# An image-tower block on one core: the edge stage's last token group and the moments of the feed-forward stage, rearranged

## The chip, the cores and the metric

The program runs on one core of a Trainium2 chip (trn2). The metric is the device time of one execution in microseconds (us); lower is better. Its five engines run side by side and meet through semaphores: PE (TensorE, matmuls), DVE (VectorE), ACT (ScalarE), POOL (GpSimd) and SP (SyncE, which here only issues DMAs).

## What is computed

Sixteen images of 3 x 256 x 256 are made gray, filtered with two Scharr kernels, and the two absolute edge maps are averaged. Each image row is then a token of 256 channels. A state-space layer (a long convolution over the 256 rows, written as FFTs in the reference) and a gated feed-forward layer with quantized weights and activations follow, each behind a layer norm and with a residual sum:

```python
h = _L0_tok_ref(x, L0_tok_scharr)                    # gray, Scharr, |.|, mean of the two
h = h + _L0_attn_ref(_layernorm(h), gamma, beta, LR, LI, CR, CI, D)
h = h + _L0_ffn_ref(_layernorm(h), w_gate, w_up, w_down)

gate = jax.nn.silu(_bitlinear(x, w_gate))            # inside _L0_ffn_ref
up = _bitlinear(x, w_up)
return _bitlinear(gate * up, w_down)                 # each _bitlinear quantizes its input per token to 127 steps
```

## The kernel before

The tokens lie in `h`, 128 rows on the partitions, 32 tiles (16 images x 2 halves) of 256 columns. There are four stages, and in all of them the order of an engine's work is the order in which the code is written: each engine runs its own list, and waits on semaphores.

**Edge stage.** It goes over 16 units of two tiles. ACT, DVE make the gray image (`red`, `to_gray`), ACT and POOL split it into a high and a low half-precision part (`high_gray`, `low_gray`), PE multiplies with banded matrices (`edges`), and DVE adds the two absolute maps into `h` (`edge_sum`). One row of each tile at the seam between the two halves is computed apart, written to HBM (`seam_rows`) and brought into `h` by a small DMA that ACT issues (`patch`). Behind it the units are taken in groups (`GROUPS`): DVE takes the moments of a group (`token_stats`, L1424), POOL makes scale and shift of them in a chain of eight small instructions (`token_chain`), for the last group DVE does (`token_scales`, L1438 to L1445). With these each unit becomes a normalized token: two scalings into `z32`, a cast `zhi` and the remainder `zlo`. For 14 units ACT does the first two (`token`, L842 and L846) and POOL the remainder (`low_part`, L628), through a ring of three buffers in `z32`; units 11 and 15 are done by DVE alone (`token`, L1456 to L1462), in the fourth buffer.

**Convolution stage.** It starts with the first matmul of `near(0)` (L1101) when all tokens are there, and goes over 16 groups of 16 channels: PE multiplies with Toeplitz blocks that SP loads from HBM (`load_toeplitz`), ACT evicts (`evict`), PE transposes back (`natural`), and DVE adds the result to `h` (`add_conv`, L1524). POOL adds state sums and a bias (L688, L694). ACT rounds the three weight matrices between evictions.

**Feed-forward stage.** It goes over the 32 tiles in four groups of eight. For a group DVE takes the moments (`stats`, L1538, 256 columns each), POOL makes mean and deviation (`deviations`), ACT subtracts the mean (`centre`, L969), DVE takes the largest of each tile (`largest`, L1545) and the input scales (`token_scales_of`), POOL the scales of the gate (`group_scales`). These pieces stand between the steps of the group before. A tile's step: ACT quantizes (`x_quantize`, L926), PE transposes (L1149), ACT evicts (`x_back`, L934), PE multiplies with the gate and up weights (`gate_up`, L1160), ACT applies silu (L946), DVE multiplies gate and up and takes the largest (`product`, L1607 and L1611), POOL quantizes (`quantize`, L743), a DMA transposes, PE multiplies with the down weights (`down`, L1179, five tiles behind), ACT scales (`y_scale`, L955), POOL adds to `h` (`add_down`, L759) and SP stores. Products go through a ring of four buffers. The first four tiles of the stage are prepared by DVE alone (`prepare_first`), in between the last addition of the convolution and the first product.

Of the kernel before, what the change touches and what calls it, by code (L numbers as in the profile page):

```python
# [9 lines left out]
def build_vit_block(nc, x, scharr, gamma, beta, lam_re, lam_im, c_re, c_im, d_skip, w_gate, w_up, w_down, out):  # L10
# [9 lines left out]
    P = 128  # L20
# [28 lines left out]
    STATS_AT = {7: ((0, 0),), 8: ((0, 1),), 9: ((1, 0),), 10: ((1, 1),), 13: ((2, 0), (2, 1)), 15: ((3, 0), (3, 1))}  # L49
    CHAIN_AT = {8: 0, 10: 1, 13: 2}  # L50
# [18 lines left out]
    PIECES_0 = (4, 4, 3, 4, 0, 2, 3, 4)  # L69
    PIECES_1 = (4, 0, 0, 1, 1, 3, 3, 3)  # L70
    PIECES = (2, 0, 0, 1, 1, 3, 3, 3)
    CENTRE_0 = {1: (4, 8), 4: (8, 12), 5: (12, 16)}
    CENTRE = {2: (8, 11), 3: (11, 14), 4: (14, 16)}
# [11 lines left out]
    with ctx:  # L85
# [33 lines left out]
        chain_bank = bank[4]  # L119
        gray_bank = bank[4].rearrange("p (b w) -> p b w", b=2)  # L120
        slot32 = [toe[:, i * BLOCKS:(i + 1) * BLOCKS] for i in range(TS - 1)] + [gray_b[:, :]]
# [83 lines left out]
        fst = sb("fst", [P, GT, 6], fp32)  # L205
        fmv = sb("fmv", [P, GT], fp32)
        fam = sb("fam", [P, GT], fp32)
        fr = sb("fr", [P, 5, GT], fp32)
        xr = sb("xr", [P, GT], fp32)
        fri = sb("fri", [P, GT], i32)  # L210
        nmean = sb("nmean", [P, GT], fp32)
# [25 lines left out]
        s_seamd = sem("s_seamd")  # L237
        s_patch = [sem(f"s_patch{i}") for i in range(NG_A)]
# [59 lines left out]
        s_fst = sem("s_fst")  # L298
        s_mean = sem("s_mean")
# [52 lines left out]
        def moment_steps(stats, mean, v, t, factor, shift):  # L352


            me, se, mo, so = (stats[:, :, i] for i in (1, 2, 4, 5))
            nc.vector.tensor_tensor(v, se, so, op=ALU.add)
            yield nc.vector.tensor_tensor(t, me, mo, op=ALU.add)
            nc.vector.tensor_scalar(mean, t, 0.5, None, ALU.mult)
            nc.vector.tensor_scalar(v, v, factor / H, shift, ALU.mult, ALU.add)
            yield nc.vector.scalar_tensor_tensor(out=t, in0=t, scalar=-0.5, in1=me, op0=ALU.mult, op1=ALU.add)  # L360
            yield nc.vector.tensor_tensor(t, t, t, op=ALU.mult)
            yield nc.vector.scalar_tensor_tensor(out=v, in0=t, scalar=factor, in1=v, op0=ALU.mult, op1=ALU.add)
# [24 lines left out]
        def _(sp):  # L387
# [78 lines left out]
            for i in range(TS - 2):  # L466
                load_toeplitz(i)
# [1235 lines left out]
```

## Time and profile before

| | us |
|---|---|
| median of 3 runs | 299.31 (299.11 to 299.37) |
| the profiled execution, its own time | 299.12 |
| its span, first to last instruction | 297.3 |
| busy: PE, DVE, ACT, POOL | 231.3, 226.4, 175.2, 195.0 |
| mean granted TensorE clock, as a share of full speed | 0.948 |

All stretches below are counted in us from the start of the span. Edge stage: 0 to 100.1. Convolution: 100.1 to 165.3, the end of PE's last transposition. Preparation: 165.3 to 176.4, the first product of DVE. Then four groups of eight products, beginning at 176.4, 209.4, 238.5 and 266.6; the last product's largest is taken by 288.6, and the rest is the end of the last tiles. Durations of neighbouring instructions overlap by some hundredths where they are pipelined.

### The profile page before, as it was taken

To read this page: it belongs to the slowest core of one execution; us is meant where nothing else is said; L and a number is where in the kernel's file an instruction comes from. 1 tells how busy PE (TensorE), PEld (TensorE's weight loads), DVE (VectorE), ACT (ScalarE), POOL (GpSimd) and SP (SyncE) were. 2 spreads that over 40 slices of the span, in tenths; PEclk is the share of its full clock that TensorE was granted. 3 is DMA by queue.
4 is the path that set the end of the run, shared out by engine and by line. 5 is a ranking of instruction groups with operands and counts; after the bars stand their busy time and mean duration, and the time that the engine had idled before them with its cause. 6 is when DMAs were issued, how large, how long until landed. Compare 5 with 4: busy or idle time off the path is not lost.

```text
span 297.3 us, 5452 instructions
## 1 busy us (share of the span) xinstructions
PE 231.3 (78%) x1840; PEld 133.9 (45%) x1840; DVE 226.4 (76%) x407; ACT 175.2 (59%) x291; POOL 195.0 (66%) x322
## 2 busy tenths in 40 slices
PE   0599969899913599798888276489699778979974
PEld 0144425344401376575677123246356444646642
DVE  4759999997855767465452889789879978979992
ACT  5535444489548614929384346576687479657740
POOL 7551842479888899965680013866786788587771
PEclk9999999999986599999999869959979999999999
DMA  6989937370099999999953000334427452645767
GB/s 209 261 229 298 300 112 214 113 243 1 36 218 218 328 217 219 208 220 217 195 96 74 0 0 1 71 71 70 108 42 172 107 107 64 149 106 121 155 154 206
DMA packets 80234, 44.07 MB, mean 148 GB/s; under 512 B 44621, under 2 KB 79821, under 8 KB 80207
## 3 DMA queue, kind: packets, MB, share of 16 engines
q1 hardware_dynamic: 80200, 43.74, 64.4%
q8 instruction: 12, 0.20, 0.3%
q14 instruction: 12, 0.10, 0.1%
q10 hardware_dynamic: 10, 0.03, 0.0%
HBM read 29.31 MB, written 4.49 MB: 114 GB/s over the span
## 4 chain that ended last, share of the span: by engine, by line
DVE 30%; POOL 24%; issue 17%; PE 11%; ACT 7%; SPq 6%; DMA 4%; POOLq 0%; ACTq 0%; DVEq 0%
POOL toe L743 6%; PE psum L1101 4%; DVE z L1474 4%; POOL h L759 3%; DVE ptm L1611 3%; POOL zlo L628 3%; DMA img<-in_x_dram 3%; DVE psum L1397 3%; POOL fr L539 3%; DVE st L1424 2%; DVE toe L1607 2%; DVE gray_b L1402 2%; DVE h L1410 2%; POOL nr L539 2%; PE psum L1115 2%
## 5 line engine op out<-in xcount | busy, mean ns | idle before, releaser
L1013 PE MATMUL psum<-mixed,bparts 128*128 128x512 f16 x288 | 66.3, 389 | 14.6 <-POOL mixed L622 10.9
L1013 PEld LDWEIGHTS psum<-mixed,bparts 128*128 128x128 f16 x288 | 28.0, 99 | 50.8 <-issue 19.7
L743 POOL TENSOR_SCALAR toe<-toe,ptm 128x1024 f16<-128x1024 f32 x31 | 34.7, 1121 | 21.4 <-DVE ptm L1623 19.4
L946 ACT ACTIVATE raw<-psum,gsc 128x1024 f32<-128x1024 f32 x32 | 35.5, 1110 | 18.4 <-POOL gsc L736 8.1
L1607 DVE TENSOR_TENSOR toe<-psum,raw 128x1024 f32<-128x1024 f32 x30 | 36.6, 1219 | 10.3 <-ACT raw L946 8.9
L1160 PE MATMUL psum<-wgT,mixed 128*128 128x512 bf16 x128 | 35.6, 403 | 10.7 <-ACT mixed L934 10.6
L1611 DVE TENSOR_REDUCE ptm<-toe 128x1 f32<-128x1024 f32 x30 | 36.4, 1212 | 0.5
L1524 DVE SCALAR_TENSOR_TENSOR h<-psum,ksc,h 128x512 f32<-128x512 f32 x16 | 14.6, 912 | 28.6 <-PE psum L1115 24.3
L1160 PE MATMUL psum<-wuT,mixed 128*128 128x512 bf16 x128 | 35.5, 403 | 0.0
L622 POOL TENSOR_TENSOR mixed<-gray_b,mixed 128x512 f16<-128x512 f32 x16 | 18.1, 1133 | 24.3 <-ACT mixed L816 24.2
L1179 PE MATMUL psum<-wdT,toe 128*128 128x256 f16 x256 | 34.1, 277 | 0.0
L1101 PE MATMUL psum<-toe,zhi 128*32 128x128 f16 x448 | 26.6, 325 | 6.1 <-POOL zlo L628 6.1
L694 POOL TENSOR_TENSOR h<-h,bias 128x512 f32<-128x512 f32 x16 | 28.8, 1841 | 0.0
L1101 PEld LDWEIGHTS psum<-toe,zhi 128*32 128x32 f16 x448 | 23.6, 235 | 10.1 <-POOL zlo L628 7.0
L1179 PEld LDWEIGHTS psum<-wdT,toe 128*128 128x128 f16 x256 | 25.5, 100 | 3.0
L816 ACT ACTIVATE mixed<-gray_b 128x512 f16<-128x512 f32 x16 | 10.1, 630 | 23.2 <-DVE gray_b L1402 23.2
L1160 PEld LDWEIGHTS psum<-wgT,mixed 128*128 128x128 bf16 x128 | 12.0, 102 | 22.9 <-ACT mixed L934 13.8
L1101 PE MATMUL psum<-toe,zlo 128*32 128x128 f16 x224 | 22.1, 319 | 0.0
L1160 PEld LDWEIGHTS psum<-wuT,mixed 128*128 128x128 bf16 x128 | 13.2, 103 | 17.0 <-issue 2.7
L926 ACT ACTIVATE mixed<-img,xsc 128x256 f16<-128x256 f32 x32 | 16.2, 507 | 7.1 <-DVE xsc L1554 7.1
L759 POOL TENSOR_TENSOR h<-h,mixed 128x256 f32<-128x256 f32 x28 | 20.0, 726 | 0.5
L842 ACT ACTIVATE z<-h,nr 128x256 f32<-128x256 f32 x28 | 15.1, 587 | 8.0 <-POOL zlo L628 8.0
(229 smaller groups left out, 491.2 us busy)
## 6 DMA issues: line engine op xcount, KB each, us to landing
img<-in_x_dram SPq DMA_DIRECT2D x16, 768.0 KB, 6.5
toe<-filters SPq DMA_DIRECT2D x14, 512.0 KB, 9.7
out_dram<-h SPq DMA_DIRECT2D x32, 128.0 KB, 2.0
toe<-filters SPq DMA_DIRECT2D x14, 256.0 KB, 10.1
raw<-in_L_ffn_w_gate_dram SPq DMA_DIRECT2D x1, 1024.0 KB, 7.3
img<-in_L_ffn_w_up_dram SPq DMA_DIRECT2D x1, 1024.0 KB, 12.0
img<-in_L_ffn_w_down_dram SPq DMA_DIRECT2D x1, 1024.0 KB, 14.7
gray_b<-filters SPq DMA_DIRECT2D x2, 512.0 KB, 10.5
```

The costliest lines, as they stand in the source:

```text
L622: pool.tensor_tensor(gparts[:, u % PS, 1, :, 1:H + 1], gray[:, u % GS], gparts[:, u % PS, 0, :, 1:H + 1], op=ALU.subtract).then_inc(s_glo, 1)
L694: pool.tensor_tensor(h[:, t, ch], h[:, t, ch], bias[:, s:s + 1, ch].broadcast_to((P, B, UC)), op=ALU.add).then_inc(s_hb, 1)
L743: pool.tensor_scalar(pq[:, n % QR, :], prod[:, n % PR, :], ptm[:, 2, n % TR:n % TR + 1], HMAGIC, op0=ALU.mult, op1=ALU.add).then_inc(s_pq, 1)
L759: pool.tensor_tensor(h[:, n, :], h[:, n, :], ysb[:, n % YR, :], op=ALU.add).then_inc(s_out, 1)
L926: nc.scalar.activation(xq[:, c % 2:c % 2 + 1, :], cen_slots(r + c // GT, c % GT, 1), ACT.Copy, bias=HMAGIC, scale=xsc[:, bass.ds(n, 1)]).t ...
L946: nc.scalar.activation(gate[:, c % 2].rearrange("p (j n) -> p j n", j=2), psum[:, 0:2, :], ACT.Silu, scale=gsc[:, 0, bass.ds(n, 1)]).then_ ...
L1013: last = T.matmul(dst, bparts[:, bp, 3 * o + dx, :], gparts[:, u % PS, gp, :, dx:dx + H], start=(dx + i == 0), stop=(dx + i == 4))
L1101: last = T.matmul(psum[32 * j:32 * j + NT, 4 + g % 2, P * q:P * q + P], z[:, 0:NT, g * CG + c], blocks[:, c // CR, :, c % CR, e], start=(k ...
L1160: last = T.matmul(bank[b0 + j], xT[:, c % 2, k, :], w[:, k, IC // 2 * j:IC // 2 * (j + 1)], start=(k == 0), stop=(k == KC - 1))
L1179: last = T.matmul(dst, pT[:, c % QR, o, :], wdT[:, o, :], start=False, stop=(o == IC - 1))
L1607: V.tensor_tensor(prod[:, n % PR].rearrange("p (j n) -> p j n", j=2), psum[:, 2 + 2 * (n % 2):4 + 2 * (n % 2), :], gate[:, n % 2].rearrang ...
L1611: V.tensor_reduce(ptm[:, 0, n % TR:n % TR + 1], prod[:, n % PR, :], axis=AX.X, op=ALU.max, apply_absolute_value=True).then_inc(s_am, 1)
```

## The change

It has two parts, and the moves that make room for them.

Edge stage: the last two token groups become one of four units, 12 to 15, with one chain, on DVE. The seam row of units 14 and 15 is no longer patched by a DMA at the end: the small DMA brings it into a spare piece of `toe` ahead (`load_row`, behind step 12), and DVE copies it to `h` on one partition (`seam_copy`). DVE takes the tokens of units 14 and 15, through a PSUM bank and not `z32`; ACT has units 0 to 13, and its ring has four buffers. POOL's third chain moves behind the remainders of tokens 3 to 5. SP loads the up and down weights ahead of the filters and not between the Toeplitz blocks.

Feed-forward stage: the moments of columns 0 to 175 of all tiles are taken in the convolution behind groups 10 to 13 (`head_stats`: two tiles in one instruction, 352 columns), and only those of the last 80 columns behind it (`tail_stats`, two tiles, 160 columns); POOL joins the two. The last group of channels is added for the first four tiles alone, and for the others later. POOL and not DVE makes the deviation of the first four tiles, and those of groups 0 and 1 before the loop; those of groups 2 and 3 stand at step 5 of the group two ahead. PE transposes the next tile ahead of the gate matmul, and ACT evicts and quantizes ahead of silu. The centring of a group is spread over steps 0, 2, 4 and 5 of the group before, two tiles each (step 1 has four more in the first).

```diff
-    GROUPS = ((0, 4), (4, 8), (8, 12), (12, 14), (14, 16))
+    GROUPS = ((0, 4), (4, 8), (8, 12), (12, 16))
-    NG_P = 4
+    NG_P = 3
+    ROW_UNITS = (14, 15)
-    DVE_TOKENS = (11, 15)
+    DVE_TOKENS = (14, 15)
-    ZR = UG - 1
+    ZR = UG
+    HEADS_AT = {10: (0, 3), 11: (3, 7), 12: (7, 12), 13: (12, 16)}
+    CA = CG * (min(HEADS_AT) + 1)
+    CB = H - CA
+    STATS_IN = ({1: (0, 2), 2: (2, 4)}, {0: (0, 2), 2: (2, 4)})
+    LARGEST_IN = ({3: 0, 4: 1, 5: 2, 6: 3}, {1: 0, 3: 1, 5: 2, 6: 3})
+    SCALES_IN = 6
...
-            load_weights(0)
+            for i in range(3):
+                load_weights(i)
             sp.wait_ge(s_kpair, 1)
             sp.dma_start(filters.rearrange("p l c e -> p (l c e)"), kpair.rearrange("p l c e -> p (l c e)")).then_inc(s_kd, 16)
...
-            for i in range(TS - 2):
-                load_toeplitz(i)
-            for i in (1, 2):
-                load_weights(i)
-            for i in (TS - 2, TS - 1):
+            for i in range(TS):
                 load_toeplitz(i)
...
             low_part(5)
-            token_chain(3)
+            token_chain(2)
+            for i in range(6, 10):
+                low_part(i)
...
+            def spread(r, cols, centred):
...
+                tt(d, head_mean, tail_mean, ALU.subtract)
+                if centred:
+                    ts(t, d, -CA / H, None, ALU.mult)
+                    pool.tensor_tensor(nmean[:, r % 2, cols], t, tail_mean, op=ALU.subtract).then_inc(s_mean, 1)
+                tt(v, head_m2, tail_m2, ALU.add)
+                tt(d, d, d, ALU.mult)
...
+                tt(y, v, half_power[:, cols], ALU.pow)
...
+            first_deviations()
             deviations(0)
+            deviations(1)
+            group_scales(0)
             for n in range(NT + 1):
                 if n > LAG:
                     add_down(n - LAG - 1)
                 r, c = divmod(n, GT)
-                if r == 0 and c == 3:
-                    group_scales(0)
-                if r < NT // GT - 1:
-                    if c == (1 if r else 4):
-                        deviations(r + 1)
-                    if c == 7:
-                        group_scales(r + 1)
+                if r < NT // GT - 2 and c == 5:
+                    deviations(r + 2)
+                if r < NT // GT - 1 and c == 7:
+                    group_scales(r + 1)
...
             def step(r, c, tiles_left=True, centred=None):
+                first = r == 0 and c == 1
                 if from_start(r, c, LAG + 1):
                     y_scale(r, c - LAG - 1)
+                if tiles_left:
+                    x_back(r, c)
+                if tiles_left and GT * r + c < NT - 1:
+                    x_quantize(r, c + 1)
+                if centred is not None and first:
+                    centre(r, *centred)
                 if from_start(r, c, 1) and (tiles_left or c == 0):
                     silu(r, c - 1)
-                if tiles_left:
-                    x_back(r, c)
-                if tiles_left and not (isinstance(r, int) and GT * r + c == NT - 1):
-                    x_quantize(r, c + 1)
-                if centred is not None:
+                if centred is not None and not first:
                     centre(r, *centred)
...
             edge_sum(NU - 1)
-            token(0)
-            for half in range(2):
-                token_stats(NG_A - 1, half)
+            seam_copy(1)
+            token_stats(NG_A - 1, 1)
             token_scales(NG_A - 1)
-            token(1)
+            for i in range(len(DVE_TOKENS)):
+                token(i)
             state_products(0)
...
+                if g < NG - 1:
+                    add_tiles(g, slice(0, NT)).then_inc(s_cadd, 1)
+                if g in HEADS_AT:
+                    head_stats(*HEADS_AT[g])
...
-                for i in range(FIRST):
-                    ins = V.bn_stats(fst[:, i, :], h[:, i, :])
-                link(ins)
...
+                link(add_tiles(NG - 1, cols))
+                for i in range(FIRST // 2):
+                    ins = tail_stats(i)
+                ins.then_inc(s_fst0, 1)
...
-                for ins in moments:
-                    link(ins)
-                for ins in rsqrt_steps(v, y, fri[:, cols], t):
-                    link(ins)
-                link(V.tensor_tensor(an, fam[:, cols], y, op=ALU.mult))
+                add_tiles(NG - 1, slice(FIRST, NT)).then_inc(s_cadd, 1)
+                dve.wait_ge(s_cadd, NG)
+                for i in range(FIRST // 2, GT // 2):
+                    stats(0, i)
+                dve.wait_ge(s_dev, 1)
+                link(V.tensor_tensor(an, fam[:, cols], fr[:, 0, 3, cols], op=ALU.mult))
...
+                for i in range(GT // 2):
+                    stats(1, i)
+                for i in range(FIRST, GT, 2):
+                    largest(0, i)
+                last_scales(0)
```

How the lists move is shown at three places: of before and of the change apart.

DVE at the end of the edge stage, from the edge sum of unit 15 on (st: moments of a group; z, zhi, zlo: a unit's token). Before:

```order
L1413 TENSOR_REDUCE h<-psum 128x512
L1456 TENSOR_SCALAR z<-h,nr 128x256 x2
L1460 CAST zhi<-z 128x512
L1462 TENSOR_TENSOR zlo<-z,zhi 128x512
L1424 BN_STATS st<-h 128x6 x2
L1438 TENSOR_SCALAR psum<-st 128x4
```

Now:

```order
L1429 COPY h<-toe 1x512
L1420 TENSOR_REDUCE h<-psum 128x512
L1429 COPY h<-toe 1x512
L1441 BN_STATS st<-h 128x6 x2
L1455 TENSOR_SCALAR psum<-st 128x8
```

The token of unit 11 is gone from between the last edge sum and the last moments, and two one-partition copies of the seam row stand around that edge sum; the chain is over eight tiles, not four. Both of DVE's tokens come behind the chain.

PE, one step of the feed-forward loop (ident: the transposition of x; wgT, wuT: gate and up; wdT: down). Before:

```order
L1160 MATMUL psum<-wgT,mixed 128x512 x4
L1160 MATMUL psum<-wuT,mixed 128x512 x4
L1145 REGISTER_ALU
L1149 MATMUL psum<-ident,mixed 128x128 x2
L1175 REGISTER_ALU
L1177 MATMUL psum<-wd_sum,one 128x256
L1179 MATMUL psum<-wdT,toe 128x256 x8
```

Now:

```order
L1151 REGISTER_ALU
L1155 MATMUL psum<-ident,mixed 128x128 x2
L1168 MATMUL psum<-wgT,mixed 128x512 x4
L1168 MATMUL psum<-wuT,mixed 128x512 x4
L1183 REGISTER_ALU
L1185 MATMUL psum<-wd_sum,one 128x256
L1187 MATMUL psum<-wdT,toe 128x256 x8
```

The transposition for the next tile now stands ahead of the gate matmul of the tile before it.

POOL in the first group of the feed-forward loop, up to the gate's scales of group 1 (toe<-toe,ptm: the two quantizations of a pair; ysc: their down scales; h<-h,mixed: add_down; gsc: the gate's scales). Before, from the end of the deviation of group 1 on:

```order
L539 TENSOR_TENSOR fr<-fr 128x8
L743 TENSOR_SCALAR toe<-toe,ptm 128x1024 x2
L753 TENSOR_TENSOR ptm<-ptm,gsc 128x2
L755 TENSOR_SCALAR ysc<-ptm,wq 128x2
L759 TENSOR_TENSOR h<-h,mixed 128x256
L743 TENSOR_SCALAR toe<-toe,ptm 128x1024 x2
L753 TENSOR_TENSOR ptm<-ptm,gsc 128x2
L755 TENSOR_SCALAR ysc<-ptm,wq 128x2
L759 TENSOR_TENSOR h<-h,mixed 128x256
L539 TENSOR_TENSOR fr<-fam,fr 128x8
L536 TENSOR_SCALAR fr<-fr 128x8
L734 TENSOR_SCALAR gsc<-fr,wq 128x8
```

Now, from the end of the deviation of group 2 on:

```order
L525 TENSOR_SCALAR fr<-fr 128x8
L528 TENSOR_TENSOR fr<-fr 128x8
L763 TENSOR_TENSOR h<-h,mixed 128x256
L747 TENSOR_SCALAR toe<-toe,ptm 128x1024 x2
L757 TENSOR_TENSOR ptm<-ptm,gsc 128x2
L759 TENSOR_SCALAR ysc<-ptm,wq 128x2
L763 TENSOR_TENSOR h<-h,mixed 128x256
L528 TENSOR_TENSOR fr<-fam,fr 128x8
L525 TENSOR_SCALAR fr<-fr 128x8
L738 TENSOR_SCALAR gsc<-fr,wq 128x8
L739 TENSOR_SCALAR gsc<-fr,wq 128x8
L740 TENSOR_SCALAR gsc<-fr,wq 128x8
```

The deviation that stands in this group is now that of the group two ahead, and one pair of quantizations lies between it and the gate's scales of the next group where two pairs did.

## Rows read from the trace of the kernel before

**Rows 1.** Windows view, preparation and the four groups: us, busy (x instructions) of each engine, PEclk, DMA share, GB/s

```profile
165.30:176.40 11.10, 4.18 (x12) 1.49 (x12) 10.15 (x44) 2.62 (x6) 0.00 (x0) 0.69 0.00 0
176.40:209.40 33.00, 24.81 (x135) 13.22 (x136) 28.99 (x53) 21.61 (x44) 20.64 (x52) 0.90 0.27 48
209.40:238.50 29.10, 24.84 (x152) 14.44 (x150) 25.54 (x40) 20.20 (x40) 21.96 (x43) 0.94 0.50 109
238.50:266.60 28.10, 23.75 (x152) 13.99 (x152) 23.89 (x31) 20.54 (x41) 22.10 (x43) 1.00 0.52 113
266.60:288.60 22.00, 20.76 (x140) 13.02 (x140) 20.66 (x25) 15.70 (x28) 16.64 (x25) 1.00 0.62 134
```

**Rows 2.** Timeline, edge stage's end, DVE: start, us, engine, line, instruction [idle before <- releaser]

```profile
70.65 0.69 DVE L1402 SCALAR_TENSOR_TENSOR gray_b<-img,psum 128x512 f32<-128x512 f32 x1
...
82.91 1.22 DVE L1413 TENSOR_REDUCE h<-psum 128x512 f32<-128x1024 f32 x1 [0.38 <-PE psum L1013]
...
84.81 0.43 DVE L1460 CAST zhi<-z 128x512 f16<-128x512 f32 x1
...
91.93 1.31 DVE L1424 BATCH_NORM_STATS2 st<-h 128x6 f32<-128x512 f32 x2 [5.96 <-DMA h<-seam_rows]
...
95.54 0.16 DVE L1445 TENSOR_TENSOR nr<-psum,nr 128x4 f32<-128x4 f32 x1
...
96.92 1.42 DVE L1460 CAST zhi<-z 128x512 f16<-128x512 f32 x1
98.38 0.69 DVE L1462 TENSOR_TENSOR zlo<-z,zhi 128x512 f16<-128x512 f32 x1
```

**Rows 3.** Timeline, the same stretch, ACT and its DMA queue (ACTq)

```profile
76.44 0.63 ACT L846 ACTIVATE zhi<-z 128x512 f16<-128x512 f32 x1
...
84.86 0.20 ACTq L802 DMA_DIRECT2D h<-seam_rows  x1
90.14 1.09 ACT L842 ACTIVATE z<-h,nr 128x256 f32<-128x256 f32 x2 [4.71 <-POOL zlo L628]
...
91.80 1.08 ACT L842 ACTIVATE z<-h,nr 128x256 f32<-128x256 f32 x2
```

**Rows 4.** Timeline, the same stretch, POOL

```profile
74.98 0.20 POOL L536 TENSOR_SCALAR nr<-st 128x8 f32<-128x8 f32 x1 [0.86 <-DVE st L1424]
...
79.14 3.39 POOL L628 TENSOR_TENSOR zlo<-z,zhi 128x512 f16<-128x512 f32 x3
```

**Rows 5.** Timeline, PE, the first matmul of the convolution

```profile
100.14 0.41 PE L1101 MATMUL psum<-toe,zhi 128*32 128x128 f16 x4 [6.11 <-POOL zlo L628]
```

**Rows 6.** The page's slices (40 of 7.43 us): what the DMA engines moved

```profile
GB/s 209 261 229 298 300 112 214 113 243 1 36 218 218 328 217 219 208 220 217 195 96 74 0 0 1 71 71 70 108 42 172 107 107 64 149 106 121 155 154 206
```

**Rows 7.** Timeline, DVE: an addition of the convolution, and the first moments behind it

```profile
161.58 0.75 DVE L1524 SCALAR_TENSOR_TENSOR h<-psum,ksc,h 128x512 f32<-128x512 f32 x1 [2.13 <-PE psum L1115]
...
166.14 1.41 DVE L1560 BATCH_NORM_STATS2 fst<-h 128x6 f32<-128x256 f32 x4
```

**Rows 8.** Timeline, first group, POOL: deviation, quantizing a pair, add_down, gate's scales

```profile
190.25 0.21 POOL L539 TENSOR_TENSOR fr<-fst 128x8 f32<-128x8 f32 x1
...
195.40 2.35 POOL L743 TENSOR_SCALAR toe<-toe,ptm 128x1024 f16<-128x1024 f32 x2
...
198.49 0.73 POOL L759 TENSOR_TENSOR h<-h,mixed 128x256 f32<-128x256 f32 x1
...
206.00 0.20 POOL L539 TENSOR_TENSOR fr<-fam,fr 128x8 f32<-128x8 f32 x1
```

**Rows 9.** Timeline, first group, ACT: centring of four tiles, and a silu

```profile
191.15 1.70 ACT L969 ACTIVATE img<-h,nmean 128x256 f32<-128x256 f32 x4 [3.69 <-POOL nmean L713]
...
207.69 1.11 ACT L946 ACTIVATE raw<-psum,gsc 128x1024 f32<-128x1024 f32 x1 [1.54 <-POOL gsc L736]
```

**Rows 10.** Timeline, first group, PE: the gate matmuls of a tile behind a wait

```profile
194.18 1.89 PE L1160 MATMUL psum<-wgT,mixed 128*128 128x512 bf16 x4 [3.13 <-ACT mixed L934]
```

**Rows 11.** Waits view, 238.5 to 266.6, DVE: total, times, longest, in us

```profile
DVE toe L1607 <- ACT raw L946: 2.4, 3, 1.8
```

More of the change, by code:

```diff
@@ L2 @@
 from contextlib import ExitStack
-from itertools import chain, islice
 import concourse.bass as bass
@@ L350, in from_start @@
             return not isinstance(g, int) or GT * g + c >= lag
[L352 to L362, printed above, removed]
-        def rsqrt_steps(v, y, yi, t):
-            yield nc.vector.tensor_scalar(yi, v.bitcast(i32), -0.5, 1597463007.0, ALU.mult, ALU.add)
-            src = yi.bitcast(fp32)
-            for _ in range(3):
-                yield nc.vector.tensor_tensor(t, src, src, op=ALU.mult)
-                yield nc.vector.scalar_tensor_tensor(out=t, in0=t, scalar=-0.5, in1=v, op0=ALU.mult, op1=ALU.mult)
-                yield nc.vector.scalar_tensor_tensor(out=y, in0=t, scalar=1.5, in1=src, op0=ALU.add, op1=ALU.mult)
-                src = y
         def tokens_of(u):
@@ L669, in _ @@
             pool.wait_ge(s_zero, 4)
-            for i in range(6, len(ACT_TOKENS)):
+            for i in range(10, len(ACT_TOKENS)):
                 low_part(i)
@@ L881, in _ @@
             patch(3)
-            for i in range(6, 9):
-                token(i)
-            patch(4)
-            for i in range(9, len(ACT_TOKENS)):
+            for i in range(6, len(ACT_TOKENS)):
                 token(i)
@@ L1114, in natural @@
                 for q in range(CG // 4):
[L1115 removed]
+                    last = T.matmul(natural_bank(g)[:, P * q:P * q + P], ybuf[:, g % 2, P * q:P * q + P], ident32[:, :],
                                     is_transpose=True, start=False, stop=True, skip_group_check=True)
@@ L1154, in gate_up @@
                 pe.wait_ge(s_xTs, n + 1)
+                if not from_start(r, c, 2) and c == 1:
+                    pe.wait_ge(s_cadd, NG)
                 for w, b0, freed, done, slots in ((wgT, 0, s_silu, s_gate, 1), (wuT, 2 + 2 * (c % 2), s_prod, s_up, 2)):
@@ L1422, in token_stats @@
                         dve.wait_ge(s_nrp, g - 1)
+                if half and b > ROW_UNITS[0]:
+                    dve.wait_ge(s_rowc, len(ROW_UNITS))
                 for i in range(count // 2 * half, count // 2 * (half + 1)):
@@ L1558, in prepare_first @@
                 cols = slice(0, FIRST)
[L1559 to L1566 removed]
+                link(add_tiles(NG - 1, cols))
+                for i in range(FIRST // 2):
+                    ins = tail_stats(i)
+                ins.then_inc(s_fst0, 1)
+                dve.wait_ge(s_fst0, 1)
+                mean, d, an = (fmv[:, i, :] for i in range(3))
+                link(V.tensor_tensor(d, head_m[:, cols, 1], tail_m[:, cols, 1], op=ALU.subtract))
+                link(V.scalar_tensor_tensor(out=mean, in0=d, scalar=CA / H, in1=tail_m[:, cols, 1], op0=ALU.mult, op1=ALU.add))
                 for i in range(0, FIRST, 2):
                     for k in range(i, i + 2):
[L1569 removed]
+                        ins = V.tensor_scalar(cen[:, k, :], h[:, k, :], fmv[:, 0, k:k + 1], None, ALU.subtract)
                     link(ins)
```

179 lines of the change are left out of this document (93 added, 86 removed).

## The prediction

> **What bounds the kernel now.** I read the stages first, in the windows view [rows 1], then each stage's end in the timeline. In the preparation DVE is busy 10.15 of 11.10 us. The next three groups take 33.00, 29.10 and 28.10 us for eight tiles, with DVE busy 28.99, 25.54 and 23.89: DVE is the bound there, with waits of 3.6 to 4.2 us a group on top. The fourth takes 22.00, with PE and DVE both busy 20.7: 2.75 a tile, the pace of PE.
>
> The edge stage ends otherwise. DVE takes its last edge sum at 82.91, a token behind it by 85.97, and then stands idle 5.96 us for the row DMA that ACT issued at 84.86; it lands at 91.93 [rows 2, 3]. Moments (1.31), the chain (to 95.70) and the token of unit 15 (to 99.07) follow one after the other. ACT waits too, 4.71 us up to 90.14, for a ring buffer that POOL frees late, since POOL, behind three remainders from 79.14 on, makes its fourth chain and clears Toeplitz slots first [rows 3, 4]. PE has waited 6.11 us at the convolution's first matmul, at 100.14 [rows 5]: two chains end there at nearly the same time, and both must get shorter.
>
> **The change part by part.** The sum is made against the profiled execution's own 299.12 us; the median is 299.31, so .19 is added at the end.
>
> *A, edge tail.* ACT's side: POOL's third chain takes 4.16 (74.98 to 79.14) and now stands behind the remainder of token 5, whose cast ends at 77.07; remainder 1.13, so the chain runs 78.25 to 82.45 [rows 3, 4]. ACT's period is 1.66 a token [rows 3]; the six tokens of units 8 to 13 end at 92.4, and the last remainder at 93.55. POOL's clears (between the tenth and eleventh remainder) fit, since remainders at 1.13 run faster than tokens at 1.66. DVE's side: last edge sum until 84.13, a copy of 512 elements on one partition (no such row; between .35, half an f32 pass of .69, and .69: I take .6, nearest to the full pass), moments 1.31, chain 2.46 as in the rows (93.24 to 95.70): 88.5. Then two tokens. Such a token took 1.9 when POOL was quiet (84.05 to 85.97, cast .43) and 3.37 when POOL subtracted beside it (95.70 to 99.07, cast 1.42) [rows 2]. Now the operand lies in PSUM. The gray sum with a PSUM operand took .69 at 70.65 while POOL worked [rows 2]; I take .75 + .7 + .75 = 2.2 a token, which gives 92.9 to 93.0. First moments of the last group still wait for a row DMA, that of units 12 and 13, issued at 76.5 as before. But the weights' 2 MB are on the queues now: their buffers are free after the last gray sum, 71.4, and at 328 to 200 GB/s [rows 6] they take 6.4 to 10.5 us, until 77.8 to 81.9. The moments stand at 80.15 in DVE's list. If the DMA takes 7.07, as the row under a full queue did, DVE stalls 3.4; if it passes at once, nothing. I take .5, since it need not wait beyond the weights' end; both ends stay in the range. With .5 DVE ends at 93.5. Convolution starts at 93.6 and not 100.1: **−6.5**.
>
> The Trainium skill (DMA: Bandwidth & Descriptors, Queues, rings and completion order) says that each DMA engine takes turns between queue rows packet by packet, so that a small transfer on ACT's queue should not stand behind SP's weights. By it the stall is nothing and the sum stays; by the measured 7.07 us alone DVE would end at 96.4 and the sum be 2.8 less. The row speaks against the page, which is why the upper end is kept.
>
> *B, head moments.* Sixteen instructions of 352 columns behind additions 10 to 13, in numbers 3, 4, 5 and 4. Between the price of 256 columns (1.41/4 = .35) and of 512 (1.31/2 = .66) [rows 2, 7] I take .45: 1.4 to 2.3 us a group. DVE waits 2.13 before an addition [rows 7], so nothing shows; at .66 about 2.2 would overflow in all. The Toeplitz loads start some 2 us later, behind the weights, but have no weights between them: **0**.
>
> *C, preparation.* DVE's 24 moment steps for the first four tiles fall to a few; the first gate scales are now made on POOL in a deviation of 5.15 [rows 8]. Counted from the end of the last transposition: first four tiles added and their tail moments .27 each, 1.1; deviation 5.15; three small instructions to the mean .5: 6.75. ACT now takes four centres (1.70) ahead of the first silu (1.11) [rows 9], so the first product stands at 9.75 and not 11.1: **−1.3**. If POOL is later than that, nothing is won.
>
> *D, group 0.* DVE's first four products with their extras take about 12.15 (eight passes of 1.22, four tail moments of .27, one largest of .69, scales). Then POOL works in a row: a pair (3.1, 195.40 to 198.49), the deviation of two groups ahead 5.15, an add .73, a pair 3.1, an add .73, the gate's scales 1.7 (206.00 to 207.69) [rows 8, 9]: 14.5. Silu 1.11: the ninth product at 27.9 instead of 33.0, **−5.1**. DVE's own work would be 25.0 (its 23.89 of group 2, and four tail moments): POOL sets the end, a new wait of about 2.
>
> *E, group 1.* The same chain has one add more, 15.15, behind 12.1 of DVE; silu 1.11 and .6 for gate matmuls at the low clock after the wait (1.89 for four [rows 10]): 29.0 against 29.10, **−.1**. The wait for POOL's scales eats what DVE wins.
>
> *F, group 2.* No deviation stands there any more, so the waits of 2.4 on ACT's silu [rows 11] go but for the one at the end: DVE busy stays at 23.89, 28.10 becomes 25.7: **−2.4**. *G, group 3 and the end* are PE's pace: **0**.
>
> Sum −6.5 −1.3 −5.1 −.1 −2.4 = −15.4; 283.7 for the profiled execution, 283.9 for the median.
>
> **The rivals.**
> *R1, POOL does not bind at the two group ends.* The groups then fall to DVE's own work and the usual silu wait, 25.0 + 1.2 = 26.2 against 27.9 and 29.0: 4.5 less, **279.4**. For it: POOL is busy only 65% of the first group. Against it: in rows 9 the silu waited 1.54 for just these scales, and POOL's list puts the deviation ahead of them.
>
> *R2, the edge gain is partly given back.* The row DMA stands behind the weights (stall 3.4) and DVE's tokens take the noisy 3.37: 88.5 + 3.4 + 6.75 = 98.7 instead of 93.6, **289.1**. For it: both prices are in rows 2 and 3. Against: the PSUM operand's .69 beside POOL, and the weights ending before 81.9.
>
> The Trainium skill (VectorE: DVE Perf Modes, Why PSUM operands drop a tier) says that an fp32 operand in PSUM takes away the mode that uses both SBUF ports. By it a token from PSUM costs its full passes always and never the 1.42 of the cast; R2 would be left with the stall alone, 286.7. No row here shows such a cast, so R2 keeps both.
>
> *R3, slower: TensorE stays at its low level.* The granted clock is .90 in the first group and .94 in the second [rows 1], and the gate matmuls behind a 3.13 wait ran at the 1.2 GHz level, .47 each [rows 10]. If POOL's new waits at the group ends keep PE there, a tile costs 5.5 (twice 2.75). All of group 1 so: 44.0 against 29.0, 298.9, which is the point from which it decides; half of group 2 as well, 4 × 2.3: **308.1**. Against it: PE got its clock back after every such wait of before, and 1.00 stands in both later groups.
>
> *R4, the head moments do not hide.* They cost what 512 columns do and overflow by 2.2: **286.1**.
>
> **How the numbers follow.** Forecast .53; R1 .15, since the chain behind D and E, priced from rows throughout, would have to be over 2 us shorter; R2 .20, since its two causes have rows; R4 .05; R3 .07, of which .02 about the same and .05 slower. About .6 us, .2%, is what a measurement here can tell from no change. That makes .93 faster, .02 same, .05 slower. The range goes from 278.5 (a little below R1) to 291.5 (R2, with the gain of C missing, 1.3, and half that of F, 1.2); R3 and the lowest part of R1 are left out.
>
> **What would show it.** Right: first matmul of the convolution near 93.6; DVE's list without a wait for the row of 5.96 and with two tokens of about 2.2; no addition of groups 11 to 14 later than PE's transposition; first product 9.75 after the last transposition; groups of 27.9, 29.0, 25.7 and 22, and the ninth and seventeenth products waiting for silu, silu for POOL's scales, with POOL busy without a gap before them. Wrong: a stall at the first moments of the last group or tokens of 3.4 (R2); groups of 26 at POOL idle (R1); a granted clock under .8 in groups 1 and 2 (R3); additions late behind head moments (R4).

## The result, and the profile after

| | before | changed |
|---|---|---|
| median | 299.21 (298.80 to 299.37, 4 runs) | 285.24 (284.26 to 286.80, 4 runs) |
| ratio to before, 95% interval | | 0.954 (0.9489 to 0.9591) |
| the profiled execution, own time and span | 299.12, 297.3 | 286.01, 284.2 |
| a second series, beside other variants | 299.02 | 284.61 (284.10 to 285.90, 6 runs), 0.9532 (0.9502 to 0.9562) |

The change makes the kernel 14.0 us faster; 283.9 was forecast, 1.3 us too low and well inside the range. The windows view of the kernel after has the stages of [rows 1]: convolution, preparation, the four groups (the last up to the last product's largest). Columns are stretch, us, then busy time of PE, PEld, DVE, ACT and POOL with the number of instructions, PEclk, DMA share, GB/s.

```profile
94.56:159.82 65.26, 57.92 (x912) 44.17 (x912) 43.31 (x55) 35.43 (x29) 46.89 (x26) 0.97 0.97 180
159.82:171.03 11.21, 5.43 (x23) 2.49 (x24) 10.36 (x38) 5.62 (x15) 6.24 (x22) 0.70 0.01 2
171.03:199.39 28.36, 21.84 (x120) 11.40 (x119) 24.12 (x39) 19.37 (x38) 22.07 (x55) 0.94 0.35 56
199.39:227.49 28.10, 23.76 (x160) 14.49 (x157) 23.52 (x33) 20.28 (x41) 22.02 (x43) 1.00 0.53 113
227.49:253.37 25.88, 24.35 (x149) 14.35 (x150) 22.88 (x32) 19.48 (x38) 17.45 (x30) 0.93 0.57 122
253.37:275.55 22.18, 21.03 (x143) 13.12 (x141) 20.82 (x25) 14.67 (x26) 17.18 (x25) 1.00 0.63 134
```

The same kernel was profiled again in the second series. Its windows, from the preparation to the third group:

```profile
159.26:170.58 11.32, 5.60 (x24) 2.52 (x24) 10.47 (x38) 5.49 (x14) 6.19 (x22) 0.70 0.01 2
170.58:198.76 28.18, 22.31 (x125) 11.76 (x123) 24.37 (x38) 19.40 (x38) 21.95 (x54) 0.94 0.31 57
198.76:226.83 28.07, 23.45 (x152) 13.89 (x152) 23.49 (x34) 20.25 (x41) 21.98 (x43) 1.00 0.53 113
226.83:251.47 24.64, 22.78 (x149) 13.82 (x150) 22.74 (x32) 19.40 (x38) 17.40 (x29) 1.00 0.59 128
```

The two executions agree to within 0.35 us in every term but the third group: 25.88 at a granted clock of .93 against 24.64 at 1.00. The eight experiments below that keep the changed feed-forward part with its order of a step had 24.63 to 24.84 there, so 25.88 is the exception. Term by term, in us against before:

| term | forecast | first profile | second profile |
|---|---|---|---|
| A, edge tail (100.14 to first matmul) | -6.5 | -5.6 (94.56) | -5.9 (94.23) |
| B, convolution (65.11 before) | 0 | +.15 | -.1 |
| C, preparation (11.13 before) | -1.3 | +.1 | +.2 |
| D, group 0 (33.0) | -5.1 | -4.7 | -4.85 |
| E, group 1 (29.1) | -.1 | -1.0 | -1.0 |
| F, group 2 (28.1) | -2.4 | -2.2 | -3.5 |
| G, group 3 and the end | 0 | +.15 | +.15 |
| sum | -15.4 | -13.1 | -15.0 |

**Edge tail.** DVE in the timeline of the changed kernel (start, us, engine, line, instruction, idle before and its releaser):

```profile
80.51 1.29 DVE L1441 BATCH_NORM_STATS2 st<-h 128x6 f32<-128x512 f32 x2
...
82.81 0.40 DVE L1429 COPY h<-toe 1x512 f32<-1x512 f32 x1
83.28 1.23 DVE L1420 TENSOR_REDUCE h<-psum 128x512 f32<-128x1024 f32 x1
84.54 1.08 DVE L1429 COPY h<-toe 1x512 f32<-1x512 f32 x1
...
89.52 1.00 DVE L1473 TENSOR_SCALAR psum<-h,nr 128x256 f32<-128x256 f32 x2
90.55 0.69 DVE L1477 CAST zhi<-psum 128x512 f16<-128x512 f32 x1
...
93.76 0.69 DVE L1479 TENSOR_TENSOR zlo<-psum,zhi 128x512 f16<-128x512 f32 x1
```

None of DVE's instructions from 80.51 on waits: the 5.96 us of [rows 2] are gone, and the moments of units 12 and 13 at 80.51 did not wait for their row DMA. POOL and PE at the same place:

```profile
87.98 1.84 POOL L607 MEMSET toe<- 64x1024 f32 x2 [0.23 <-POOL zlo L617]
89.90 4.49 POOL L617 TENSOR_TENSOR zlo<-z,zhi 128x512 f16<-128x512 f32 x4
```

```profile
94.56 0.44 PE L1107 MATMUL psum<-toe,zhi 128*32 128x128 f16 x4 [7.61 <-DVE zlo L1479]
```

POOL's last remainder ends at 94.39, DVE's last at 94.45: the two chains still end together, and the first matmul stands 5.6 us earlier.

**Preparation.** DVE behind the gate scales of the first four tiles, up to the first product:

```profile
167.89 1.00 DVE L1555 BATCH_NORM_STATS2 tail_st<-h 128x6 f32<-128x160 f32 x4
169.01 1.48 DVE L1577 TENSOR_REDUCE fam<-img 128x2 f32<-128x512 f32 x2
...
171.03 1.22 DVE L1649 TENSOR_TENSOR toe<-psum,raw 128x1024 f32<-128x1024 f32 x1
```

The product does not wait; 3.1 us of DVE's own work for groups 0 and 1 stand in front of it. Beside it, POOL waits for DVE's moments of tiles 4 to 7 before it makes their mean, and ACT centres them from there:

```profile
167.21 0.20 POOL L528 TENSOR_TENSOR fr<-head_st,tail_st 128x4 f32<-128x4 f32 x1 [1.42 <-DVE tail_st L1555]
```

```profile
168.07 1.71 ACT L977 ACTIVATE img<-h,nmean 128x256 f32<-128x256 f32 x4 [0.89 <-POOL nmean L700]
```

ACT's first silu then ends at 170.78, 0.25 before DVE comes to the product.

**End of group 0.** POOL from the second pair to the gate's scales of group 1, ACT's silu and DVE's ninth product behind them:

```profile
183.68 2.34 POOL L747 TENSOR_SCALAR toe<-toe,ptm 128x1024 f16<-128x1024 f32 x2 [2.04 <-DVE ptm L1665]
...
197.83 0.28 POOL L740 TENSOR_SCALAR gsc<-fr,wq 128x8 f32<-128x8 f32 x1
```

```profile
198.19 1.11 ACT L954 ACTIVATE raw<-psum,gsc 128x1024 f32<-128x1024 f32 x1 [0.97 <-issue]
```

```profile
199.39 1.22 DVE L1649 TENSOR_TENSOR toe<-psum,raw 128x1024 f32<-128x1024 f32 x1 [0.46 <-ACT raw L954]
```

The scales are out at 198.11, and silu starts 0.08 later. The word "issue" stands here, and at the end of group 1, for the wait for these scales.

**End of group 1.** POOL's chain from the sixth pair through the deviation to the scales, ACT's silu behind it, and DVE's seventeenth product:

```profile
211.09 2.34 POOL L747 TENSOR_SCALAR toe<-toe,ptm 128x1024 f16<-128x1024 f32 x2 [1.20 <-DVE ptm L1665]
...
214.83 0.21 POOL L528 TENSOR_TENSOR fr<-head_st,tail_st 128x8 f32<-128x8 f32 x1
...
220.82 2.35 POOL L747 TENSOR_SCALAR toe<-toe,ptm 128x1024 f16<-128x1024 f32 x2
...
225.93 0.28 POOL L740 TENSOR_SCALAR gsc<-fr,wq 128x8 f32<-128x8 f32 x1
```

```profile
226.29 1.11 ACT L954 ACTIVATE raw<-psum,gsc 128x1024 f32<-128x1024 f32 x1 [3.38 <-issue]
```

```profile
217.35 0.16 DVE L1665 SCALAR_TENSOR_TENSOR ptm<-ptm,gsc 128x2 f32<-128x2 f32 x1
...
227.49 1.23 DVE L1649 TENSOR_TENSOR toe<-psum,raw 128x1024 f32<-128x1024 f32 x1 [2.84 <-ACT raw L954]
```

The pair released at 217.51 is quantized at 220.82 only, since POOL is in the deviation from 214.83 to 219.91 and in an addition behind it; the scales are out at 226.21, and silu starts 0.08 later.

### The profile page after: what moved, and what is told of

It is laid out like the page before. It is cut to its first block, busy times and chain, and to the rows that moved or that the text cites. A ratio compares the mean times of both kernels' runs of the same rounds, so it can differ in the third digit from the quotient of the medians.

```text
span 284.2 us, 5438 instructions
## 1 busy us (share of the span) xinstructions
PE 227.9 (80%) x1840; PEld 133.4 (47%) x1840; DVE 228.6 (80%) x395; ACT 173.9 (61%) x291; POOL 194.5 (68%) x325
## 4 chain that ended last, share of the span: by engine, by line
DVE 28%; POOL 22%; issue 17%; PE 13%; ACT 10%; SPq 6%; DMA 4%; POOLq 0%; ACTq 0%; DVEq 0%
POOL toe L747 5%; POOL fr L528 4%; PE psum L1168 4%; POOL zlo L617 4%; PE psum L1107 3%; DVE ptm L1653 3%; DMA img<-in_x_dram 3%; DVE z L1491 3%; DVE toe L1649 3%; DVE psum L1404 3%; ACT img L862 3%; POOL h L763 2%; DVE gray_b L1409 2%; DVE h L1417 2%; PE psum L1121 2%
## 5 line engine op out<-in xcount | busy, mean ns | idle before, releaser
L1019 PEld LDWEIGHTS psum<-mixed,bparts 128*128 128x128 f16 x288 | 27.9, 99 | 51.2 <-issue 20.5
L1168 PE MATMUL psum<-wuT,mixed 128*128 128x512 bf16 x128 | 34.6, 395 | 0.0
L1541 DVE SCALAR_TENSOR_TENSOR h<-psum,ksc,h 128x512 f32<-128x512 f32 (+2 forms) x17 | 14.8, 873 | 21.1 <-PE psum L1121 18.5
L685 POOL TENSOR_TENSOR h<-h,bias 128x512 f32<-128x512 f32 x16 | 27.2, 1759 | 0.0
L963 ACT ACTIVATE mixed<-psum,ysc 128x256 f32<-128x256 f32 x28 | 13.3, 474 | 14.5 <-PE psum L1187 14.5
L901 ACT ACTIVATE mixed<-psum 128x512 f32<-128x512 f32 x16 | 9.5, 625 | 17.5 <-PE psum L1107 17.5
```

Source lines behind the costliest of these rows:

```text
L685: pool.tensor_tensor(h[:, t, ch], h[:, t, ch], bias[:, s:s + 1, ch].broadcast_to((P, B, UC)), op=ALU.add).then_inc(s_hb, 1)
L1019: last = T.matmul(dst, bparts[:, bp, 3 * o + dx, :], gparts[:, u % PS, gp, :, dx:dx + H], start=(dx + i == 0), stop=(dx + i == 4))
L1168: last = T.matmul(bank[b0 + j], xT[:, c % 2, k, :], w[:, k, IC // 2 * j:IC // 2 * (j + 1)], start=(k == 0), stop=(k == KC - 1))
```

## The experiments

A time in us is the median of a variant; the figures in parentheses behind it are its ratio to the kernel before, measured in the same series, and the 95% interval of that ratio (a range of times, where one is given, stands first). Times of stages are from one profile of each variant.

**One part at a time.** Of the diff in front, the edge part with the loads of the weights alone, and the rest alone.

> The kernel before with the edge part of the change alone (units 12 to 15 as one group, copied seam row, the new split of tokens, weights loaded ahead); the feed-forward stage as before. Theory that the two parts stand by themselves: the first matmul of the convolution comes at 94.5 instead of 100.1, all behind it keeps its length, 299.2 - 5.6 = 293.6. Rival that the edge gain is partly lost in the convolution (Toeplitz loads now start behind the weights): first matmul at 94.5 but the convolution longer than 65.2 by 1 us or more, 295 or above.

> The kernel before with the feed-forward part alone; the edge stage as before. Theory that the parts stand by themselves: groups of 28.4, 28.1 and 25.9 instead of 33.0, 29.1 and 28.1 and a preparation of 11.2, so 299.2 - 7.8 = 291.4. Rival that the moments in the convolution need the edge part's room (the weights loaded ahead): the last additions stand later and it takes 293 or more.

Measured 293.38 (0.9814, 0.978 to 0.9847) and 291.51 (0.9747, 0.9715 to 0.9779) against 299.37 in this series. The parts give 6.0 and 7.9 us, together 13.9 of the 14.0: they stand by themselves. What the single moves within the edge part give was not measured. With the edge part alone the first matmul came at 94.77 and the convolution took 64.7; with the rest alone the groups took 28.6, 28.1 and 24.65.

**Where POOL makes the deviation.**

```diff
-                if r < NT // GT - 2 and c == 5:
+                if r < NT // GT - 2 and c == 3:
                     deviations(r + 2)
```

> The changed kernel with the deviation of the group two ahead at step 3 of a group and not at step 5, so that POOL makes it in its idle time before a pair and not in the chain behind the fourth and sixth products. Theory that POOL's list sets the time of the ninth and the seventeenth product: the scales of group 1 come about 0.9 us earlier (then the fifth product's own wait decides), those of group 2 about 3.3 earlier, and the product after them 2.8: together 3 to 3.7 less, 281.5 to 282.3. Rival that silu waits there for something else (the input scales of the next group, PE): no change, 285.2 within 0.6. Rival that the delayed pairs hold up the down matmuls and ACT's list: slower by 1 or more.

Measured 284.22 (282.77 to 285.39; 0.9498, 0.9448 to 0.9547), 1.0 and 0.4 us under the two series of the changed kernel, where 3 to 3.7 were expected; the intervals overlap, so a gain is not shown. Counted from the first product, the scales of group 1 were out 2 us earlier, but the wait went elsewhere. In group 1 of that kernel, PE, then ACT, then DVE, each waiting for the one before:

```profile
219.20 0.40 PE L1185 MATMUL psum<-wd_sum,one 128*128 128x256 f16 x1 [3.52 <-DMA toe<-toe]
```

```profile
221.34 0.47 ACT L963 ACTIVATE mixed<-psum,ysc 128x256 f32<-128x256 f32 x1 [2.03 <-PE psum L1187]
```

```profile
224.10 1.23 DVE L1649 TENSOR_TENSOR toe<-psum,raw 128x1024 f32<-128x1024 f32 x1 [2.22 <-ACT raw L954]
```

A pair that POOL quantizes late is transposed late; PE waits for it at the down matmul, ACT at `y_scale`, and silu stands behind that. So the mechanism of the third theory is there, though the kernel is not slower: a chain of 5 us in front of a pair delays that pair on all the engines behind it.

**The order of a step.** `gate_up` ahead of `x_transpose` on PE, `silu` ahead of `x_back` and `x_quantize` on ACT, as before.

> The changed kernel with the order of a step as before on PE (gate and up matmuls, then the transposition of the next tile) and on ACT (silu, then eviction and quantization, then centring). Theory that the transposition ahead is what took the 2.4 us of waits for silu out of group 2: PE waits again about 0.3 to 1 us a tile for the eviction, group 2 goes from 25.9 back to 28, groups 0 and 1 lose about 1 each, the preparation wins 1 since silu no longer stands behind four centres: 288 to 289. Rival that the waits went because centring was spread and no deviation stands in group 2: within 0.6 of 285.2, or faster.

Measured 288.17 (0.9628, 0.9582 to 0.9674): 2.9 slower, the size expected, in other places. Group 2 became only 0.7 to 2 us longer (26.62) and group 1 0.9 (29.01), group 0 not at all (27.66); the preparation, which was to win 1, lost 1.7 (12.88). There DVE waits for centres that now stand behind a silu on ACT:

```profile
168.34 1.11 ACT L954 ACTIVATE raw<-psum,gsc 128x1024 f32<-128x1024 f32 x1 [2.26 <-DVE gsc L1611]
...
170.01 1.70 ACT L977 ACTIVATE img<-h,nmean 128x256 f32<-128x256 f32 x4
```

```profile
170.94 1.48 DVE L1574 TENSOR_REDUCE fam<-img 128x2 f32<-128x512 f32 x2 [1.78 <-ACT img L977]
```

In the changed kernel the four centres stand ahead of silu, which the prediction had put down as a cost of 1.7; this run shows that they keep DVE supplied. It turns the order back on PE and on ACT together, so the share of each in the longer groups is not known.

**Weights between the Toeplitz blocks again.** SP's list as before the change, everything else changed.

> The changed kernel with the up and down weights loaded between the Toeplitz blocks again, as before. Theory that the weights ahead cost the row DMA nothing (no wait stands before the first moments of the last group in the changed kernel) and that the Toeplitz blocks were early enough either way: first matmul at 94.5 to 95.3 as in the runs so far, convolution 65.2, no change within 0.9. Rival that the order had to change because the convolution now starts 5.6 us earlier: the same first matmul, but PE waits for Toeplitz blocks behind the weights, convolution longer by 1 to 4 us, 286 to 289.

Measured 285.21 (0.9541, 0.9503 to 0.9579): no change, but by two opposite effects. The first matmul came at 94.92 and no moments waited. PE then waited for blocks, as the rival has it:

```profile
157.86 0.42 PE L1110 MATMUL psum<-toe,zhi 128*32 128x128 f16 x4 [1.67 <-DMA toe<-filters]
```

The convolution took 66.80, 1.5 more, and the preparation 10.29, 0.9 less: DVE used PE's wait for the head moments that otherwise stand late, and its first tail moments begin 0.4 us after the last transposition and not 1.4.

**Head moments earlier.**

```diff
-    HEADS_AT = {10: (0, 3), 11: (3, 7), 12: (7, 12), 13: (12, 16)}
+    HEADS_AT = {10: (0, 5), 11: (5, 9), 12: (9, 13), 13: (13, 16)}
```

> The changed kernel with the head moments distributed 5, 4, 4, 3 over the groups 10 to 13 and not 3, 4, 5, 4. Theory that the last additions stand late because of the moments in front of them (4.00 us for the five behind group 12, and the addition of group 14 at 160.22, 1.2 us after PE had it ready): the first tail moments come 0.5 to 1 us earlier after the last transposition and the whole as much: 284.2 to 284.7. Rival that POOL's additions beside them set the price (0.8 each beside one, 0.45 without): the waits move to other groups, PE is held up at group 12, no change within 0.9.

Measured 285.26 (0.954, 0.9501 to 0.958): no change. The convolution took 65.83, 0.6 more, and the preparation 10.89, 0.3 less. Behind groups 10 to 12 the moments cost 0.75 to 0.83 each in the mean (the last three 0.46), and the additions behind them follow without any wait, so that DVE is late from there on:

```profile
147.22 3.77 DVE L1552 BATCH_NORM_STATS2 head_st<-h 128x6 f32<-128x352 f32 x5
150.91 0.72 DVE L1541 SCALAR_TENSOR_TENSOR h<-psum,ksc,h 128x512 f32<-128x512 f32 x1
151.56 3.31 DVE L1552 BATCH_NORM_STATS2 head_st<-h 128x6 f32<-128x352 f32 x4
```

The rival's number was right and its reason was not: POOL's last addition ends at 151.0, and the eight moments behind groups 11 and 12, which come after it, cost as much.

**What the deviations cost POOL.** In one kernel the deviations of groups 2 and 3 are one chain of 16 columns in group 0; in another, POOL makes only their means.

```diff
-                if r < NT // GT - 2 and c == 5:
-                    deviations(r + 2)
+                if n == 3:
+                    last_deviations()
```

> The changed kernel with the deviations of groups 2 and 3 joined into one chain of 16 columns at step 3 of group 0 (the moments of group 3 taken in group 0 for it, four small DVE instructions earlier), so that POOL issues 13 small instructions less and none in group 1. Theory that POOL's work is the limit of groups 0 and 1: group 0 keeps its 28.4 or loses 1, group 1 falls from 28.1 to 26, as group 2 has it: 1 to 2.1 less, 283.1 to 284.2. Rival that the delayed pairs hold up the down matmuls as in the run with the deviations at step 3: group 0 becomes 30 and the sum stays at 285 or more.

> The changed kernel in which POOL makes only the means of groups 2 and 3 (three small instructions) and leaves out their deviations, ten instructions of 4.3 us in each of groups 0 and 1; the scales of those groups use an older deviation. It measures what the chain costs. Theory that POOL's list sets the ninth and the seventeenth product: group 0 loses 1 to 2, group 1 1.9 to 2.8, 280.5 to 282.5. Rival that the input scales or PE stand as late: less than 1 in all, 284.3 or more.

The joined chain measured 282.34 (0.9444, 0.9407 to 0.9481), the means alone 279.52 (0.9348, 0.931 to 0.9385); the two variants just above stood at 285.2 and 285.3 in the same series. Windows of groups 0 and 1, joined first:

```profile
170.96:201.54 30.58, 24.14 (x120) 12.33 (x119) 24.66 (x41) 19.44 (x37) 23.27 (x54) 0.83 0.33 52
201.54:226.20 24.66, 23.16 (x156) 14.34 (x155) 22.73 (x31) 20.20 (x40) 17.62 (x30) 1.00 0.65 129
```

```profile
170.29:197.63 27.34, 21.93 (x123) 11.81 (x122) 23.75 (x38) 19.32 (x37) 18.10 (x43) 0.94 0.30 58
197.63:222.50 24.87, 23.06 (x154) 14.00 (x152) 23.01 (x34) 20.18 (x40) 18.43 (x33) 1.00 0.58 128
```

Both theories of the joined chain were right in part: group 0 rises to 30.6, as the rival has it, and group 1 falls by 3.4, more than hoped, so that the whole is less than either had it. Without the chains 5.7 us go, more than expected; in the profiles group 1 loses 3.2 and group 0 0.8 against the second profile of the changed kernel. POOL's chain is thus what group 1 pays for. In group 0 it gives the ninth product its time, but with the chain gone something else holds the group at 27.34; the next run shows what.

**The chain in pieces.** Means at step 5 of the group two ahead; the other ten instructions at steps 1, 3 and 5 of the group one ahead. The second variant cuts up the deviation of group 1 too.

```diff
-                if r < NT // GT - 2 and c == 5:
-                    deviations(r + 2)
+                if 2 <= r + 1 < NT // GT and c in (1, 3, 5):
+                    rest(r + 1, c // 2)
+                if r < NT // GT - 2 and c == 5:
+                    means(r + 2)
```

> The changed kernel with the deviations of groups 2 and 3 cut into pieces: the means at step 5 of the group two ahead (0.8 us), the other ten instructions at steps 1, 3 and 5 of the group one ahead (1.5, 1.7 and 1.2 us). Nothing is left out. Theory that POOL's pairs have 1 to 2 us of slack each, and that a long chain in front of one pair holds up a down matmul and with it PE and ACT: group 0 falls to 27.3 and group 1 to 25 to 26 as in the run with the means alone, 279.5 to 281.5 in all. Rival that POOL's work as such, not its order, is the limit: the pieces cost what the chain cost, 284 or more.

> As the run with the spread chain, with the deviation of group 1 cut in the same way: its means ahead of the loop, the rest at steps 1, 3 and 5 of group 0, so that the scales of group 0 and the first pair come about 1.7 us earlier on POOL. Theory: the first down matmul and ACT's first y_scale, for which the sixth product waited 1.6, come earlier, group 0 falls to 26 to 26.8, 0.5 to 1.5 less than the spread chain alone. Rival: the pieces in group 0 hold up its pairs instead, no change against the spread chain or up to 1 more.

> The changed kernel itself once more, beside the two variants on the same chip, as the measure for them: 285.2 within 0.9, ratio to before 0.954.

The pieces measured 280.94 (279.67 to 281.47, 6 runs; 0.9391, 0.9362 to 0.9421), the second variant 281.08 (0.9406, 0.9374 to 0.9439), the changed kernel beside them 284.61 (0.9532, 0.9502 to 0.9562). The first is the fastest version found that leaves nothing out, 3.7 us under the changed kernel. Its groups 0 to 2:

```profile
171.39:197.15 25.76, 20.25 (x123) 11.10 (x122) 23.68 (x38) 19.21 (x37) 18.09 (x43) 1.00 0.38 62
197.15:222.87 25.72, 23.55 (x157) 14.14 (x154) 23.52 (x34) 20.32 (x41) 22.34 (x43) 1.00 0.57 123
222.87:247.70 24.83, 22.66 (x149) 13.84 (x150) 22.90 (x32) 19.40 (x38) 21.03 (x40) 1.00 0.59 127
```

In group 1, at a granted clock of 1.00 in both, POOL does as much as in the changed kernel (22.34 busy against 22.02) in 2.4 us less: not its work but the length of one chain was the bound.

In group 0 the clock has a share. PE waits 2.8 us for the transposition of the first pair in both kernels; behind that wait the next gate matmuls ran at the 1.2 GHz level in the changed kernel (second profile, first here) and at 2.4 GHz with the pieces:

```profile
182.36 0.28 PE L1185 MATMUL psum<-wd_sum,one 128*128 128x256 f16 x1 [2.79 <-DMA toe<-toe]
...
183.54 1.91 PE L1168 MATMUL psum<-wgT,mixed 128*128 128x512 bf16 x4
```

```profile
183.22 0.28 PE L1217 MATMUL psum<-wd_sum,one 128*128 128x256 f16 x1 [2.84 <-DMA toe<-toe]
...
184.32 1.03 PE L1200 MATMUL psum<-wgT,mixed 128*128 128x512 bf16 x4
```

The sixth product comes 4.21 us after the fifth in the first and 2.88 in the second. In the changed kernel that costs nothing, since POOL's chain sets the ninth product anyway: the run with the head moments earlier has 2.86 there and a group 0 of 28.47. Without the chain it counts: the kernel with the means alone had the low level at this place (1.88 for four, 4.45 between the products), and its group 0 took 27.34 against 25.76 here, though POOL has less to do in it. So a part of the 2.4 us by which group 0 is shorter with the pieces, about 1.3 (4.21 less 2.88, an estimate), hangs on a level that may not be granted each time; why it differs behind equal waits is not shown.

The second variant brought nothing more. Its group 0 took 27.47 at a granted clock of .87, so whether the earlier first pair is worth something was not settled.

## Why the prediction was right, and where it was off

The main mechanism held: POOL's chain gives the ninth and the seventeenth product their time, as forecast. The sum, 14.0 of 15.4, is closer than its terms, and that is partly luck: A and C promised 2.1 to 2.3 us too much, and E, with F in the second profile, some 1 and 1.1 too little.

**D**: the second pair was released 12.55 after the first product (12.15 forecast), POOL's chain took 14.43 (14.5), and the ninth product came at 28.36 (27.9). The wait of DVE in front of it is 0.46 and not about 2, because DVE had already waited 1.59 and 1.36 for silu at the sixth and the seventh product, which the prediction did not have. **E**: POOL's chain took 15.12 (15.15) but began at 11.7 and not 12.1, and the .6 for a low clock was wrong: the gate matmuls of the seventeenth product were done before silu's wait ended. Hence 28.1 and not 29.0. The low level came one product later, in the first profile alone, and counts in F.

**R1** is refuted for the changed kernel. What it describes came in the kernel with the pieces: groups of 25.76 and 25.72 where R1 has 26.2. Its 65% for POOL in the first group is a misreading: [rows 1] give 20.64 of 33.00, 63%.

**C was wrong.** The sum followed POOL and ACT and left out DVE's own list. POOL had the first deviation ready at 165.79, 6.0 us after the last transposition (6.25 forecast). But it then waited 1.42 for the moments of tiles 4 to 7, which stand in DVE's list behind the input scales of the first four tiles and the rest of the last addition. The mean came 8.2 after the last transposition and not 6.75, and silu ended at 11.0, where 9.75 was forecast. DVE's list, busy 10.36 of the 11.21 us, has the moments of group 1, the largest of tiles 4 to 7 and their scales in front of the first product as well, and reaches it 11.2 after the last transposition. So the gain of 1.3 did not come. That silu comes behind the centres is no cost either, as the run with the old order shows.

**A was 0.6 to 0.9 too large.** The ten other profiles of kernels with this edge stage have their first matmul at 94.20 to 95.31, never at 93.6. On ACT's side the third chain ended at 82.90 and not 82.45, the last cast at 92.92, and POOL's clears held back the last four remainders by .3 more ("the clears fit" was wrong): 94.39 instead of 93.55. On DVE's side the last edge sum ended .4 later: a subtraction at 78.06 took 1.49 where it had taken .73 before, and the first of the two copies, of which the sum counts one, stood ahead of the edge sum. The second copy took 1.08 and not .6 (the first .40), and a token from PSUM 2.48 and not 2.2, of it cast .69; the .5 for the row DMA was not needed. R2 did not come: no stall, and no 1.42 for a cast.

The Trainium skill (VectorE: DVE Perf Modes, Why PSUM operands drop a tier) fits the casts here: both .69, though POOL worked beside them, where the cast from SBUF had taken .43 and 1.42 [rows 2]. What the Trainium skill says of turns between queue rows (DMA: Bandwidth & Descriptors, Queues, rings and completion order) was not settled: the row DMA issued at 77.16 was in place by 80.51, but the weights issued at 72.14 had landed by then too, 8.0 us after their issue, and with the weights elsewhere there was no wait either.

**B** came out at nothing in the convolution itself, since what the head moments cost too much fell behind the last transposition, into C. The head moments cost .60 in the mean of the 16 (9.67 in all) and not .45. The five behind group 12 took 4.00, and the first tail moments begin 1.4 us after the last transposition. R4's mechanism was there, and its price is contained in C's 11.2: where DVE had time to catch up, in the run with the weights between the blocks, the preparation took 10.29.

**F** gave 2.2 and 3.5. In the second profile DVE idles 1.9 us in group 2, as forecast (25.7 less 23.89), but its busy time, which was to stay at 23.89, is 22.74; the term was too small by that. The difference between the two executions goes with the clock, below. **R3** did not come: groups 1 and 2 show 1.00 and .93.

## What to carry to other kernels

A chain of small instructions on an engine that also feeds a pipeline can set the pace at the place where it stands, even where the engine is idle a fifth of the time (POOL was busy 22.02 of the 28.10 us of group 1). Cut into pieces that fit the gaps between the regular work, the same instructions cost little: group 1 took 25.72 with the pieces and 24.87 with ten of its thirteen instructions left out, against 28.1. The whole kernel took 280.94 and 279.52; the intervals of the two overlap. Moving such a chain as a whole only moves the wait: follow the late item through the DMA, the matmul and the in-order list of the engine behind it. Where a step is said to start earlier, follow the list of every engine that meets there, the consumer's own work above all.

## What was not expected of the hardware

The same kernel's third group took 25.88 and 24.64 in two profiles with equal instructions. At the group's start PE waited 1.14 us in the slower one and 1.12 in the faster one. Behind that wait the gate and up matmuls of one tile ran at the 1.2 GHz level in the slower one and at 2.4 GHz in the faster one; the gate matmuls, slower first:

```profile
227.55 1.83 PE L1168 MATMUL psum<-wgT,mixed 128*128 128x512 bf16 x4 [1.14 <-ACT raw L954]
```

```profile
226.88 1.02 PE L1168 MATMUL psum<-wgT,mixed 128*128 128x512 bf16 x4 [1.12 <-ACT raw L954]
```

The windows show .93 and 1.00 as the granted clock. So equal waits, here and the 2.8 us in group 0, were followed by either level, and the length of the wait alone does not tell which. Whether the 1% spread between executions of the changed kernel (284.10 to 286.80) is all of this kind was not tried.

Most moments of 352 columns took about 0.50, but four of the 16 took 0.96 to 1.25. They begin at 150.0, 153.9, 155.8 and 157.0; beside the last three POOL does nothing, and the DMA that transposes the down weights is busy beside the first of these three alone (153.2 to 155.8). What slows DVE there was not tried.

A copy of 512 elements on one partition took 0.40 at one time and 1.08 less than two us later, within 0.01 in all eleven profiles of this edge stage. The first begins 0.05 before a remainder of POOL does. The second begins at 84.54 in the middle of one that lasts from 84.19 to 85.34, and ends 0.28 after it. The slow cast of [rows 2] does the same: it ends at 98.34, 0.28 after the remainder of 96.91 to 98.06. That DVE waits for POOL's instruction in both fits these times, but no run tested it.
